# The order of GpSimd's scatters and gathers in the first layer of a graph network

### What is the reference?

```python
src, dst = (edge_index[0], edge_index[1])
for i in range(L):
    msg = jax.nn.relu(x[src] + edge_attr)
    aggr = jax.ops.segment_sum(msg, dst, num_segments=N_NODES)
    h = x + aggr
    h = h @ W1[i] + b1[i]
    h = jax.nn.relu(_bn(h, g_mlp[i], be_mlp[i]))
    h = h @ W2[i] + b2[i]
    h = _bn(h, g_out[i], be_out[i])
    if i != L - 1:
        h = jax.nn.relu(h)
    x = h
```

### Which lines change?

GpSimd's first-layer step was 32 scatters and then 16 gathers. Now it is 16 scatters (quarters 0 and 1), 8 gathers (half 0), 16 scatters (quarters 2 and 3) and 8 gathers (half 1). The instructions, their operands and their waits are the same; the wait for the table moves with the first gathers into the middle of step 1. The later layers call `gathers` with both halves, as they did.

```diff
--- before.py
+++ after.py
@@ -743,10 +743,10 @@
                 @block.gpsimd
                 def _(p):
 
-                    def scatter(n, nh, par):
+                    def scatter(n, nh, par, js):
                         p.wait_ge(s_fill[par], nh * 64 + 64)
                         p.wait_ge(s_slot, n * SLINKS + SLINKS)
-                        for j in range(SGG):
+                        for j in js:
                             p.wait_ge(s_pw, n * SGG + j + 1)
                             p.nop(nofuse=True)
                             for c in range(J):
@@ -755,8 +755,8 @@
                                         ap=sloti[:, par, j * J + c:j * J + c + 1], axis=0),
                                     eaS[:, j % 2, c * CW:(c + 1) * CW], None).then_inc(s_sct[j % 2], 16)
 
-                    def gathers(o):
-                        for s in range(2):
+                    def gathers(o, halves):
+                        for s in halves:
                             p.wait_ge(s_idx[s], o + l * OLD + 1)
                             p.nop(nofuse=True)
                             for j in range(J):
@@ -766,12 +766,13 @@
                                 ).then_inc(s_gx[s][j // (J // 2)], 16)
 
                     def first_layer(m, mh, par):
-                        scatter(m, mh, par)
-                        if not (isinstance(m, int) and m == 0):
-                            if isinstance(m, int) and m == 1:
-                                p.wait_ge(s_tab, ROWS * 16)
-                                p.nop(nofuse=True)
-                            gathers(m - 1)
+                        for s in range(2):
+                            scatter(m, mh, par, (2 * s, 2 * s + 1))
+                            if not (isinstance(m, int) and m == 0):
+                                if isinstance(m, int) and m == 1 and s == 0:
+                                    p.wait_ge(s_tab, ROWS * 16)
+                                    p.nop(nofuse=True)
+                                gathers(m - 1, (s,))
 
                     if l == 0:
                         by_supergroup(p, first_layer)
@@ -779,7 +780,7 @@
                         p.wait_ge(s_tab, (l + 1) * (ROWS * 16))
                         p.nop(nofuse=True)
                         with p.Fori(0, OLD) as o:
-                            gathers(o)
+                            gathers(o, (0, 1))
                     p.nop(nofuse=True)
 
                 @block.vector
```

### What does the profiler show before the change?

The page is one execution under the profiler, slowest core; times in us unless marked ns, Lnnn a source line. Parts: engine busy times, 40 slices in busy tenths (PEclk is TensorE's granted clock), DMA queues, the critical chain, the costliest instruction groups (busy, mean ns, idle before and its releaser), DMA issues. The chain is left out here.

```text
span 6639.8 us, 124367 instructions
## 1 busy us (share of the span) xinstructions
PE 5103.6 (77%) x42653; PEld 4632.6 (70%) x42654; DVE 4094.0 (62%) x8719; ACT 1946.9 (29%) x3229; POOL 4251.4 (64%) x4309
## 2 busy tenths in 40 slices
PE   2565665665666689999799999769888889988886
PEld 1555555555555589999699989657777778777775
DVE  6655655655655477777777777744555544554556
ACT  1444444444444543333433333300000000000002
POOL 3677777777777355555255555267777777777771
PEclk7777777777777799999999999966677666677775
DMA  8667666667666377777477777433333333333331
GB/s 189 212 241 246 227 242 244 224 231 245 231 238 228 118 265 260 262 265 268 173 261 267 267 264 260 142 98 82 80 81 87 80 84 79 83 84 83 82 78 45
DMA packets 672658, 1194.13 MB, mean 180 GB/s; under 512 B 215824, under 2 KB 469772, under 8 KB 659168
## 3 DMA queue, kind: packets, MB, share of 16 engines
q1 hardware_dynamic: 444510, 835.83, 36.0%
q0 software_dynamic: 137216, 285.72, 15.2%
q10 hardware_dynamic: 90754, 70.59, 3.4%
HBM read 920.33 MB, written 271.41 MB: 179 GB/s over the span
## 5 line engine op out<-in xcount | busy, mean ns | idle before, releaser
L763 POOL DMA_INDIRECT work<-table,idx x1584 | 1526.0, 963 | 1132.1 <-DVE idx L884 473.7
L1565 POOL DMA_INDIRECT work<-table,idx x1616 | 1611.3, 997 | 632.3 <-issue 508.7
L1098 PE MATMUL wps<-work 128*128 128x136 f32 x10404 | 1632.2, 303 | 183.9 <-ACT work L956 171.2
L1098 PEld LDWEIGHTS wps<-work 128*128 128x128 f32 x10404 | 1403.1, 203 | 254.3 <-ACT work L956 212.6
L852 DVE TENSOR_TENSOR work<-nps,ring 128x544 f32<-128x544 f32 (+1 forms) x1326 | 941.6, 710 | 1029.5 <-PE wps L1098 975.2
L753 POOL DMA_INDIRECT slots_d<-xden x1088 | 1096.1, 1007 | 458.8 <-issue 323.2
L956 ACT ACTIVATE work<-work 128x512 f32<-128x512 f32 (+1 forms) x1326 | 822.5, 620 | 1615.9 <-DVE work L856 1549.0
L856 DVE TENSOR_TENSOR work<-nps,ring 128x512 f32<-128x512 f32 (+1 forms) x1326 | 895.6, 675 | 57.0 <-PE nps L1087 55.5
L1587 PE MATMUL nps<-we,work 128*128 128x256 f32 x1616 | 711.3, 536 | 136.5 <-ACT work L1794 136.5
L1087 PE MATMUL nps<-zall,xden 128*128 128x128 bf16 (+1 forms) x10404 | 727.8, 220 | 11.5 <-DVE zall L897 11.5
L1623 PE MATMUL wps<-work 128*128 128x64 f32 x3232 | 585.6, 351 | 127.6 <-DVE work L1759 98.9
(11 more groups left out here) (261 smaller groups left out, 5318.1 us busy)
## 6 DMA issues: line engine op xcount, KB each, us to landing
ring<-slots_d SPq DMA_DIRECT2D x102, 3315.0 KB, 13.5
work<-in_edge_attr SPq DMA_DIRECT2D x195, 512.0 KB
xden<-in_edge_attr SPq DMA_DIRECT2D x136, 512.0 KB, 4.8
slots_d<-xden SPq DMA_DIRECT2D x68, 994.5 KB
onehot_d<-work ACTq DMA_DIRECT2D x408, 128.0 KB
work<-in_edge_attr SPq DMA_DIRECT2D x201, 256.0 KB
work<-table,idx POOLq DMA_INDIRECT x3200
slots_d<-xden SPq DMA_DIRECT2D x68, 663.0 KB
```

The lines of the kernel that those rows point to most:

```text
L763: nc.gpsimd.indirect_dma_start(gx[:, s, j * D:(j + 1) * D], None, table, bass.IndirectOffsetOnAxis(ap=idx[:, s, j:j + 1], axis=0),).then_i ...
L1098: last = nc.tensor.matmul(wps[par][:, 0:SW], emsg[:, i, t * D:(t + 1) * D], edst[:, i, t, :], start=(q == 0 and t == 0), stop=(q == QUADS ...
L1565: nc.gpsimd.indirect_dma_start(gx[:, s, j * DH:(j + 1) * DH], None, table2, bass.IndirectOffsetOnAxis(ap=idx[:, s, j:j + 1], axis=0)).then ...
```

### How long did it take before?

| what | value |
|---|---|
| median of 3 runs | 6626.12 us (6625.24 to 6636.58) |
| the profiled execution, its time | 6641.5 us |
| the profiled execution, its span | 6639.8 us |
| GpSimd busy | 4251.4 us, 64% |
| TensorE (PE) busy | 5103.6 us, 77% |
| VectorE (DVE) busy | 4094.0 us, 62% |
| ScalarE (ACT) busy | 1946.9 us, 29% |
| mean granted TensorE clock | 0.798 |

### Faster or slower?

New time over old: 1.0406, so slower.

| | before | after |
|---|---|---|
| median | 6628.16 us (6625.24 to 6636.58, 4 runs) | 6899.68 us (6888.56 to 6901.81, 4 runs) |
| the profiled execution's span | 6639.8 us | 6896.9 us |

The ratio is 1.0406, with a 95% interval of 1.0392 to 1.0420: the change makes the kernel 4% slower. The time after lies above the forecast range.

What follows compares the result with a forecast made beforehand. The prediction took GpSimd as the first layer's bound (61.8 us of a 62.45 us step) and a closed loop of 68.6 us after the change: 6.2 us more in 32 steps, 6626 + 198 = 6824 us; predicted 6825 us, range 6775 to 6875.

Steps and rivals of the forecast that it cites:

- The bound before: First layer: GpSimd bounds, with 32 scatters (41.7 us) and 16 gathers (20.1 us) making 61.8 us of a 62.45 us step.
- The path of the loop: First layer: last scatter to converted slots 15.1 us, to half 0's indices 22.3 us, then 8 gathers and 16 scatters 31.0 us.
- the loop's length: First layer, new order: 37.4 + 31.0 = 68.4 us, with wake-ups some 68.6 us, against 62.45 us a step before.
- the forecast rise of 198 us: First layer: 6.2 us more a step, in 32 steps 198 us.
- The range: Whole kernel: 6775 to 6875 us around a predicted 6825 us, with a 0.93 chance of slower.
- The way to the other side: First layer: read-back and VectorE's six quads 7 us sooner beside 8 gathers, for about 6605 us; chance of faster 0.04.

### Why was the prediction right in its mechanism and too low in its size?

**Main cause.** The kernel went from 6628.16 to 6899.68 us because GpSimd, which was never idle for long in the first layer, now waits 8.85 us in each step for the indices of half 0 (the first 8 of a step's 16 gathers): 265.6 us in 30 waits. VectorE writes these indices in the fifth of the 13 quads that it works through in a step (q = 4). In the order of before, 16 gathers and 32 scatters (61.8 us) stood between a supergroup's last scatter and the first gather that needs the indices, in the new order 8 gathers and 16 scatters (some 31 us), and the indices come 38.5 us after the last scatter. Since the last scatter of the next supergroup stands behind the wait, this is a closed loop, and its length, 70.56 us, has become the time of a step, which was 62.45 us before with 61.8 us of GpSimd's own work in it. With VectorE's adding of half 0, and with it the writing of the indices, moved ahead to q = 1, the changed order took 6667.78 us and the old order 6665.89 us, beside 6619.67 us for the kernel before on that chip: without that wait the order is worth nothing either way.

**The bound before** was said to be GpSimd, busy or issuing for 61.8 us of 62.45. Right: the three kernels in which its long waits were taken away (the two with the early indices, and a split at 24 and 8 scatters with the slot pairs written earlier too) took 62.5 to 63.6 us a step, and none went under.

**The path of the loop** (last scatter, read-back of the slots, conversion of their ids, six quads of VectorE, indices, 8 gathers, 16 scatters) was right link by link in the trace after. With only 8 scatters and 8 gathers ahead of the wait (8 scatters, 8 gathers, 24 scatters, 8 gathers) the kernel took 7209.64 us, where 7195 had been worked out from this loop with its parts as measured after the change.

**The step that failed is the loop's length**, given as 68.6 us against 70.56 measured. It is made of three parts. The time from the last scatter to the indices was taken as 37.4 us from a single step, and that step was one of the quickest: over the 31 steps that have all their parts it is 38.5 us on average before, and 38.5 after (1.1 us). The wake-up from the end of the index copy to the first gather was put at 0.2 us and is 0.8 (1093.58 to 1094.37). The 8 gathers and 16 scatters took about 31.3 us with the odd slow one among them, not 31.0. The first two make 1.7 of the 1.96 us, and in 32 steps the 1.96 us are 63 us. So the forecast rise of 198 us became one of 260 us by the steps, and of 271.5 by the medians. Both of the larger parts could be read in the trace before: the average way of 38.5 us, and the wake-up, which was 0.75 us in 24 waits for indices of the second layer (2370 to 2996 us). With these two the same sum would have given about 6877 us (an estimate, 6824 + 32 x (1.1 + 0.55)).

**The range** was too narrow for that: its top, 6875 us, allowed a loop only 1.6 us longer (50 us in 32 steps), while the single turns before ranged from 37.0 to 40.7 us in this one part.

**The way to the other side** (a shorter read-back beside fewer gathers) did not come: the read-back landed a median 12.5 us after its issue before and 12.4 us after. The part from the conversion to the indices was not quicker either, since the whole way stayed at 38.5 us.

**What the prediction left out** is the time of ScalarE's pairs of quarter 2 (the slot numbers that it writes into the edge rows of the third group of 8 scatters). They come at nearly the same time as the indices, 39.4 us after the last scatter. In the changed order that costs nothing, since the 8 gathers behind the longer wait cover it. With the order 24 scatters, 8 gathers, 8 scatters, 8 gathers the wait for the indices went and the wait for the pairs came in its place (9.75 us a step, 6938.47 us). With the pairs written earlier too, that same split took 6639.35 us, within 0.2% of the kernel before. And with the indices written early the pairs come later, 41.3 us after the last scatter where about 41 us of work stand ahead of them; this goes with the 0.6% that these two kernels stay above the kernel before.

**How the trace is read for this.** The Trainium skill, Perfetto Trace Analysis, section Optimization Strategy, says to look for the gaps on the limiting engine and for the semaphore that ends them. The trace after agrees: one gap of 8.85 us a step on GpSimd, ended by the index copy, covers the 8.11 us that a step has grown by. The Trainium skill, Perfetto Trace Analysis, section DMA Instruction — SWDGE (GPSIMD), says that the end shown for a GpSimd DMA is when its last descriptor is written, not when the data has moved. The trace before agrees: a supergroup's last scatter is shown to end at 1015.86, and the load into its edge rows, which waits for its landing, is issued at 1017.38, 1.5 us later. The read-back is the row behind it:

```profile
1017.38 0.57 SPq L652 DMA_DIRECT2D xden<-in_edge_attr  x1
1018.39 0.38 SPq L657 DMA_DIRECT2D ring<-slots_d  x1
```

### What carries over to other kernels?

When an engine that sets the pace runs two kinds of work for different consumers, the order of the two is also the slack of every loop that passes through it. For each wait of that engine, count the work that stands between what it triggers and the wait, and compare it with the time of the way round: at 31 us of work against 38.5 us of way it cost 4%, and at 41 us (24 scatters and 8 gathers) that wait was gone. Take the way round as an average with its spread, not from one turn, and look for all things that hang on the same point of the consumer: freeing one wait by the split at 24 and 8 scatters gained nothing (6938.47 us) until the second was freed too (6639.35 us).

### What did the runs show of the hardware that was not expected?

From the end of VectorE's index copy to the start of the indirect DMA that waited for it, 0.8 us went by (1093.58 to 1094.37; 0.75 us in 24 such waits of the kernel before's second layer), against 0.3 us of issue between two indirect DMAs that wait for nothing. And the 3.3 MB read-back took the same median of 12.4 to 12.5 us whether 16 gathers, or 8 gathers and then scatters, ran beside it.
